# First h tile only centred, its scale moved into the weights; a gather and half an output moved forward

## The edit

The first tile (sample 0, first 128 rows) is no longer normalized: ScalarE writes relu(x - mean) as soon as the mean is known. Its scale, which is per row, goes into the weights that meet that tile: the copy of the transposed adjacency's first half multiplies by it (VectorE), and a second one-hot matrix holds it in place of 1. GpSimd multiplies the tile's row sum by it. The second half of the transposed adjacency lies in a bank of its own and is copied back by ScalarE. Separately, GpSimd gathers the hub columns of sample 2 before it rounds the first g tile of sample 1, not after, and VectorE makes the first half of the output of sample 1's second tile ahead of the last two residuals. The order of TensorE's steps is as it was.

```diff
+        def raw_bank(k):
+            return ps_ring[RAW_UNITS[k]][:, 1]          # RAW_UNITS = (2, 1)
+        first_scale = scalehot[:, QUAD:QUAD + 1]
...
 GpSimd
+            pool.memset(scalehot[:, :], 0.0).then_inc(s_cleared, 1)
+            def centred_total():
+                n, k = CENTRED
+                pool.wait_ge(s_norm, 1)
+                pool.wait_ge(s_h[n][k], 1)
+                link(pool.tensor_scalar(h_sum[:, k, n:n + 1], centred_sum[:, :], first_scale, None, ALU.mult))
...
+            centred_total()
             bound()
...
             set_hubs_f32(0, hubs[0])
+            gather(pool, pool.tensor_copy, hubs[2], 2)
             g_high(1, 0)
-            gather(pool, pool.tensor_copy, hubs[2], 2)
...
 ScalarE
+            def h_centred(n, k):
+                act.wait_ge(s_centre, 1)
+                nc.scalar.activation(h_f32[:, n, k], x_sb[:, n, k], ACT.Relu, bias=minus_mean[:, 0:1], scale=1.0,
+                                     accum_out=centred_sum[:, 0:1]).then_inc(s_h[n][k], 1)
+            def weights_raw_back(k):
+                act.wait_ge(w_raw_transposed, 1)
+                nc.scalar.activation(w_raw[:, k], raw_bank(k)[:, k * S:(k + 1) * S], ACT.Copy
+                                     ).then_inc(w_raw_ready[k], 1)
...
             std_dev(0, 0)
-            h_tile(0, 0)
+            h_centred(0, 0)
+            weights_raw_back(1)
...
 VectorE
-                V.tensor_copy(w_raw[:, :, :].rearrange("p k s -> p (k s)"), ps_ring[2][:, 1]).then_inc(w_raw_ready, 1)
+                dve.wait_ge(s_norm, 1)
+                V.tensor_scalar(w_raw[:, k], raw_bank(k)[:, k * S:(k + 1) * S], first_scale, None, ALU.mult
+                                ).then_inc(w_raw_ready[k], 1)
...
-            norm(0, 0)
-            weights_raw_back()
+            centre(0, 0)                 # minus_mean = -mean
+            inverse_std(0, 0)
+            newton_a(0, 0)
+            newton_b(0, 0)
+            newton_c_centred(0, 0)       # the scale, into scalehot
+            weights_raw_back(0)
             row_max()
...
             output(1, 0)
+            output(1, 1, (0,))
             g_low(3, 0)
             g_low(3, 1)
-            output(1, 1)
+            output(1, 1, (1,))
...
 TensorE
-                        ins = nc.tensor.transpose(ps_ring[2][:, 1, at:at + P], adj_sb[:, m, k * P:(k + 1) * P],
+                        ins = nc.tensor.transpose(raw_bank(k)[:, at:at + P], adj_sb[:, m, k * P:(k + 1) * P],
...
+                        hot = scalehot if (n, k) == CENTRED else onehot
...
-                    pe.wait_ge(w_raw_ready, 1)
+                    pe.wait_ge(w_raw_ready[k], 1)
+                    if k == 0 and UNIT_OF["gemm1", n, m] in RAW_UNITS:
+                        pe.wait_ge(w_raw_ready[RAW_UNITS.index(UNIT_OF["gemm1", n, m])], 1)
```

More of the change, by code:

```diff
@@ L84, in adjacency_gnn_kernel @@
         onehot = sb("onehot", [P, 2 * 32])
+        scalehot = sb("scalehot", [P, 2 * 32])
+        minus_mean = sb("minus_mean", [P, 1])
+        centred_sum = sb("centred_sum", [P, 1])
         ramp = sb("ramp", [P, QUAD])
@@ L166, in adjacency_gnn_kernel @@
         w_raw_transposed = sem("w_raw_transposed")
-        w_raw_ready = sem("w_raw_ready")
+        w_raw_ready = [sem(f"w_raw_ready{k}") for k in range(KT)]
+        s_centre = sem("minus_mean_ready")
         x_in = [[[sem(f"x_in{n}_{k}_{hf}") for hf in range(NH if (n, k) == TILES[0] else 1)] for k in range(KT)]
@@ L200, in adjacency_gnn_kernel @@
         s_g = sem_per_tile("g_ready")
-        s_ghi = sem_per_tile("g_hi_ready")
-        s_glo = sem_per_tile("g_lo_ready")
+        s_ghi = sem_per_tile("g_hi_ready", 1)
+        s_glo = sem_per_tile("g_lo_ready", 1)
         s_gq = [sem(f"g_with_q_ready{k}") for k in range(KT)]
@@ L319, in adjacency_gnn_kernel @@
         PRODUCT1_RAW = (0,)
+        CENTRED = TILES[0]
+        RAW_UNITS = (2, UNIT_OF["gemm1", 0, 1])
+        def raw_bank(k):
+            return ps_ring[RAW_UNITS[k]][:, 1]
+        first_scale = scalehot[:, QUAD:QUAD + 1]
         def product1_scale(n, m):
@@ L390, in _ @@
             pool.memset(flags[:, :], 0.0).then_inc(s_cleared, 1)
-            pool.wait_ge(s_cleared, 4)
+            pool.wait_ge(s_cleared, 5)
             pool.memset(onehot[:, 32:33], 1.0).then_inc(consts, 1)
@@ L747, in identity @@
                 ci.link(V.transpose(ramp_t[:, :], ramp[:, :]))
-                dve.wait_ge(s_cleared, 4)
+                dve.wait_ge(s_cleared, 5)
                 for q in range(NQ):
@@ L764, in bias_copy, with weights_raw_back @@
                                 apply_absolute_value=True).then_inc(s_b1abs, 1)
-            def weights_raw_back():
+            def weights_raw_back(k):
                 dve.wait_ge(w_raw_transposed, 1)
-                V.tensor_copy(w_raw[:, :, :].rearrange("p k s -> p (k s)"), ps_ring[2][:, 1]).then_inc(w_raw_ready, 1)
+                dve.wait_ge(s_norm, 1)
+                V.tensor_scalar(w_raw[:, k], raw_bank(k)[:, k * S:(k + 1) * S], first_scale, None, ALU.mult
+                                ).then_inc(w_raw_ready[k], 1)
             def row_max():
@@ L837, in newton_b, with centre, newton_c_centred @@
                                         -0.5 * HS ** -2, ALU.mult, ALU.mult))
+            def centre(n, k):
+                dve.wait_ge(s_var, TURN[n, k] + 1)
+                V.tensor_scalar(minus_mean[:, 0:1], meanvar[:, n, k, 0:1], -1.0, None, ALU.mult).then_inc(s_centre, 1)
+            def newton_c_centred(n, k):
+                cn.reach()
+                dve.wait_ge(s_cleared, 5)
+                ins = V.tensor_scalar(first_scale, nrm[:, n, 2, k:k + 1], 1.5, nrm[:, n, 0, k:k + 1], ALU.add, ALU.mult)
+                ins.then_inc(s_norm, 1)
             def newton_c(n, k):
@@ L1158, in weights @@
                 pe.wait_ge(s_wscaled, KT)
-                pe.wait_ge(w_raw_ready, 1)
+                for ready in w_raw_ready:
+                    pe.wait_ge(ready, 1)
                 for k in range(KT):
@@ L1171, in colsum @@
                     for q in range(NQ):
-                        ins = MM(ps_cs[QUAD * q:QUAD * (q + 1), 0:QW], onehot[:, QUAD - n:2 * QUAD - n],
+                        hot = scalehot if (n, k) == CENTRED else onehot
+                        ins = MM(ps_cs[QUAD * q:QUAD * (q + 1), 0:QW], hot[:, QUAD - n:2 * QUAD - n],
                                  h_f32[:, n, k, q * QW:(q + 1) * QW],
```

## The program it belongs to

```python
h = maximum(layernorm(x, axis=-1), 0)          # x: (32, 256, 1024), per row of 1024
# _construct_adj(h): hubs = the 8 runners-up of the 1024 column means of h;
# each node is joined to the hubs, and each hub to all nodes
def gc(x, A, W, b):
    return einsum('bij,bjh->bih', A / A.sum(2, keepdims=True), x @ W.T + b)
y = relu(gc(swapaxes(h, 1, 2), A, adj, b1))
y = gc(y, A, adj, b2)                          # both layers use the same 256x256 adj as W
return x + swapaxes(y, 1, 2)
```

## The kernel as it stood

| What | Value |
|---|---|
| Time, median of 3 runs | 71.28 us (70.99 to 71.62) |
| Profiled execution, its own time | 71.73 us |
| Its span on the slowest core (all cores) | 69.8 us (68.7 to 69.8) |
| TensorE matmul busy | 60.8 us, 87% |
| VectorE busy | 53.5 us, 77% |
| ScalarE busy | 46.1 us, 66% |
| GpSimd busy | 35.2 us, 50% |
| TensorE's share of the chain that ended last | 53% |
| VectorE idle before the hub sum of sample 2 (43.24 us), ended by GpSimd's gather 2 | 0.75 us |
| Last store (ScalarE's queue), issue to landing | 4.1 us |
| Whole-tile stores, median to landing | 3.2 us |

### Its profile

One profiled execution on the slowest core, in us unless ns is written; L12 is line 12 of the kernel. 1 busy time (PEld: TensorE's weight loads), 2 busy tenths in 40 slices (PEclk: granted clock), 3 DMA queues, 4 the chain that ended last, 5 costly groups with the idle time before them and its releaser, 6 DMA issues.

```text
span 69.8 us, 1206 instructions; the slowest of 8 cores (68.7 to 69.8 us)
## 1 busy us (share of the span) xinstructions
PE 60.8 (87%) x306; PEld 30.7 (44%) x306; DVE 53.5 (77%) x155; ACT 46.1 (66%) x91; POOL 35.2 (50%) x107
## 2 busy tenths in 40 slices
PE   1998099999999999999999999997999999999000
PEld 1897084444354243574444444441443444446000
DVE  4766269899997988079988995999999699996200
ACT  0701600793999869959489899999999999300000
POOL 5000000736799799999996087099927925000000
PEclk9999999999999999999999999999999999999999
DMA  0787999997100000000000000000703910999840
GB/s 1 274 147 215 298 324 326 328 321 267 56 0 9 0 0 0 0 0 0 0 9 0 0 0 0 0 0 0 296 14 124 396 80 5 380 375 317 302 132 23
DMA packets 3170, 8.77 MB, mean 126 GB/s; under 512 B 340, under 2 KB 856, under 8 KB 3160
## 3 DMA queue, kind: packets, MB, share of 16 engines
q1 hardware_dynamic: 3008, 8.52, 36.1%
q10 hardware_dynamic: 152, 0.13, 0.6%
HBM read 4.46 MB, written 4.19 MB: 124 GB/s over the span
## 4 chain that ended last, share of the span: by engine, by line
PE 53%; ACT 11%; DMA 10%; issue 8%; DVE 5%; POOL 3%; ACTq 1%; SPq 1%; POOLq 0%; DVEq 0%
PE ps_ring L1239 23%; PE ps_ring L1209 21%; DMA adj_sb<-adj 10%; PE ps_cs L1173 6%; ACT g_f L617 3%; PE ps_ring L1283 2%; ACT fv L569 2%; POOL g_split L490 1%; ACT h_split L590 1%; DVE bq L898 1%; ACT g_f L602 1%; POOL hub_p L336 1%; SPq L349 1%; ACT gt L635 1%; ACT hub_p L672 1%
## 5 line engine op out<-in xcount | busy, mean ns | idle before, releaser
L1239 PE MATMUL ps_ring<-g_split,w_t 128*128 128x512 f16 (+1 forms) x78 | 15.9, 363 | 0.4 <-POOL g_split L490 0.4
L584 ACT ACTIVATE h_f<-x_sb,nmr,rstd 128x1024 f32<-128x1024 f32 x8 | 9.9, 1238 | 2.4 <-DVE nmr L846 1.7
L1239 PEld LDWEIGHTS ps_ring<-g_split,w_t 128*128 128x128 f16 x78 | 7.5, 98 | 8.9 <-issue 1.2
L965 DVE SCALAR_TENSOR_TENSOR h_f<-ps_ring,sc,x_sb 128x512 f32<-128x512 f32 (+1 forms) x16 | 10.6, 706 | 0.8 <-PE ps_ring L1239 0.6
L809 DVE BATCH_NORM_STATS2 stats<-x_sb 128x6 f32<-128x512 f32 x16 | 10.7, 677 | 0.7 <-DMA x_sb<-x 0.6
L1209 PE MATMUL ps_ring<-h_split,w_t 128*128 128x512 f16 x48 | 10.5, 379 | 0.0
L457 POOL TENSOR_TENSOR h_split<-h_f,h_split 128x1024 f16<-128x1024 f32 x4 | 8.4, 2126 | 0.2
L954 DVE SCALAR_TENSOR_TENSOR g_split<-g_f,q,g_split 128x1024 f16<-128x1024 f32 x6 | 7.5, 1276 | 0.7 <-ACT g_split L643 0.7
L617 ACT ACTIVATE g_f<-g_f,bq,sc 128x1024 f32<-128x1024 f32 x6 | 7.4, 1231 | 0.2 <-DVE bq L898 0.2
L1209 PE MATMUL ps_ring<-h_f,w_t 128*128 128x512 f32 x16 | 7.4, 605 | 0.0
L575 ACT ACTIVATE std<-meanvar,eps_t 128x1 f32<-128x1 f32 x8 | 2.3, 292 | 7.6 <-DVE meanvar L814 7.5
(11 more groups left out here) (123 smaller groups left out, 93.4 us busy)
## 6 DMA issues: line engine op xcount, KB each, us to landing
x_sb<-x SPq DMA_DIRECT2D x7, 512.0 KB, 11.2
out<-h_f SPq DMA_DIRECT2D x6, 512.0 KB, 3.2
out<-h_f SPq DMA_DIRECT2D x3, 256.0 KB, 3.7
x_sb<-x SPq DMA_DIRECT2D x2, 256.0 KB, 3.2
adj_sb<-adj SPq DMA_DIRECT2D x1, 256.0 KB, 6.9
out<-h_f SPq DMA_DIRECT2D x1, 128.0 KB, 3.6
out<-h_f ACTq DMA_DIRECT2D x1, 128.0 KB, 4.1
bias_rows<-b ACTq DMA_DIRECT2D x2, 1.0 KB
```

The source lines that it names most:

```text
L584: nc.scalar.activation(h_f32[:, n, k], x_sb[:, n, k], ACT.Relu, bias=nmr[:, n, k:k + 1], scale=rstd[:, n, k:k + 1], accum_out=h_sum[:, k, ...
L965: V.scalar_tensor_tensor(result[:, n, m, cols], place(n, m, cols), sc2[:, m:m + 1], x_sb[:, n, m, cols], ALU.mult, ALU.add).then_inc(s_o[n ...
L1239: ins = MM(place(n, m, cols), w[:, m * P:(m + 1) * P], src[:, cols], start=z == 0, stop=z == len(terms) - 1)
```

## Timing with the edit

The kernel now needs 0.74% less time.

| | before | after |
|---|---|---|
| Time, median of 12 runs each | 71.36 us (70.99 to 71.86) | 70.89 us (70.77 to 71.30) |
| Ratio to before | | 0.9926 (95% interval 0.9903 to 0.995) |
| Profiled execution, its own time | 71.73 us | 70.77 us |
| Span of the slowest core (all cores) | 69.8 us (68.7 to 69.8) | 69.0 us (68.0 to 69.0) |
| First product to second product of sample 1, slowest core | 48.72 - 10.57 = 38.15 us | 47.98 - 9.79 = 38.19 us |

By the ratio the kernel became 0.74% faster, about half a microsecond (the medians differ by 0.47 us). The few runs in which the cores of one die ran slower at a lower granted clock, or that were over 1.5% above the fastest, are left out of all ratios and averages here.

The account below looks back on a forecast made before the run. The kernel was taken as bound by where TensorE's first product starts, the few holes behind it and the stores after its last product. Sum: 71.28 - 0.0 - 0.1 - 0.2 = 71.0 us, range 70.4 to 71.6.

Parts of the forecast that it names:

- the middle: Before the second product of sample 1: gather 2 ahead of the rounding cuts TensorE's 0.40 us hole by 0.1 us.
- the end: Last stores: half output fills VectorE's 0.73 us wait, two stores leave about 0.7 us earlier, gaining 0.2 us.
- The start: Up to the first product: operands ready sooner, perhaps at 9.7 us, but TensorE's warming passes stay, so 0.0 us.
- What was said of gather 3: Before sample 1's second product: gather 3's extra microsecond (2.05 us against 1.04) falls under the residual at 45.90 us.

Follow-up runs that it names:

- start alone: The kernel before with only the centred h, the scaled weights and the scaled one-hot, gather and output as before; ratio 0.9997.
- start and gather: The whole change without the half output: centred h with its weights, and gather 2 ahead of the rounding, against the kernel before; ratio 1.0003.

## Looking back

### Why the prediction was right in its total and wrong in two of its terms

The forecast was 71.0 us, within 1%, and 70.89 us were measured, a ratio of 0.9926. That the total fits is partly luck: the saving was forecast at 0.3 us and is about 0.5, and the 0.1 us that the middle failed to give hid a part of what the end gave beyond its estimate. The main cause is the half output of sample 1's second tile, made in a hole of VectorE of 0.73 us ahead of the last two residuals. It lets the stores behind it leave about 0.7 us earlier, so the DMA engines have less left to do when the last store is issued: 0.49 MB of packets start after it, where it was 0.58 MB. Three measurements carry this. Without the half output the rest of the change is worth nothing (1.0003). With only the half output, and two waits for long-finished work that keep the later outputs on time, the kernel has the whole gain (0.9932, against 0.9926). And with the half output in place but three stores held back to about their old times, the gain is gone (0.9986), although VectorE works as early as in the change.

The last step, from fewer bytes to an earlier end, is only in part shown. With the three stores held back, all stores had still landed 3.79 us after the last issue, as with the change (3.74), and what came late was VectorE's closing instruction, 0.78 us after SyncE's. VectorE's, which follows a branch over code that these runs did not need, is the later of the two on 63 of the 80 cores of the ten profiles. On all 80 it starts 0.98 to 1.56 us after an 8 KB packet of an instruction queue has ended, while its distance from the last landing runs from -0.26 to 1.54 us. So the span seems to end, on most cores, with program code that is fetched among the stores; no kernel here tests it.

**The start, forecast at 0.0 us, was 0.0 us on the slowest core.** The argument was that ten warming passes of TensorE stand between the adjacency's transposes and the first product, and that the copied weights are ready before they end. After the change the copy ends at 9.01 us and the product begins at 9.79. The start alone gave 0.9997. One thing was missed, since only the slowest core was read: on some cores the first product did wait for h. In four profiles of kernels without the centred start such a wait is listed on 4 of 32 cores, 0.63, 0.19, 0.77 and 0.83 us; in six with it on none of 48. Over 32 cores that is an estimate of 2.42 / 32 = 0.08 us a core. The time, which goes by the slowest core, did not show it, but the average core did, and more of it: its span, over all runs, was 0.07 us shorter than before with the start alone, 0.18 us with start and gather, and with the half output 0.63 us with the start against 0.33 us without (each with a standard error of 0.04 to 0.07 us). Where the rest of that comes from is open.

**The middle, forecast at 0.1 us, gave nothing.** The step that failed is that taking gather 2 ahead of the rounding brings the residuals of sample 1 about 0.6 us sooner. The gather came up against the copy of its own product on VectorE and waited 0.56 us, the rounding behind it ended later, and the residual waited 0.46 us for the rounding: the second residual begins 2.83 us ahead of sample 1's second product, where it was 2.82. TensorE's hole went from 0.40 to 0.44 us; over all profiles it is 0.43 to 0.45 us with the gather ahead and 0.40 to 0.42 us without. What was said of gather 3 holds: it is long (2.08 us) because it stands still under a residual. The chain of waits of the kernel after, 43 to 49 us (start, length in us, what), shows it:

```profile
44.68 0.72 POOL hub_p L348 x6
45.40 1.02 issue
46.42 0.09 POOL hub_p L348
46.51 0.03 issue
46.54 0.06 POOL hub_p L348
...
46.82 1.02 POOL g_split L510 x8
```

In this chain the gather stands still for 1.02 us. By the timeline it is the sixth copy that does: it lasts from 45.26 to 46.48 us, and the seventh starts at 46.42 us; the residual on VectorE ran from 45.15 to 46.43 us. The eight hub columns set at 46.82 us, beside outputs that VectorE makes from PSUM and one operand in SBUF, took 1.02 us without such a stop. The Trainium skill, page "SBUF — State Buffer", section "SBUF: two separate sides", says that a VectorE instruction with two SBUF inputs and a GpSimd instruction that reads SBUF exclude each other for the whole instruction. The residual reads two tiles in SBUF, and the 1.02 us in this trace agree.

**The end, forecast at 0.2 us, gave about 0.5 us.** The direction and the 0.7 us by which the stores leave earlier were right; the term was mis-sized. Counted from the last issue, three whole-tile stores moved, not two (from 6.58, 5.26 and 3.88 us ahead to 7.26, 5.94 and 4.57), and a half-tile store with them (3.22 to 3.56). The stretch behind the last issue shrank from 4.77 to 4.22 us on average over the cores. Averaged over the six kernels with the half output and its stores free it is 4.36 us, over the four without it or with the stores held 4.83. The estimate of 0.2 us had been read from one core's last store (4.1 us to landing there), which after the change still takes 4.0 us on the slowest core; on average over the cores it went from 4.20 to 3.74 us. The mean over the cores and the DMA share in the windows before the end are the better gauges. The Trainium skill, page "DMA: Bandwidth & Descriptors", section "Issuing engines are not separate DMA queues", says that transfers issued from different engines run on the same 16 DMA engines and interleave. That agrees here: the last store goes out on ScalarE's queue, all others on SyncE's, and with SyncE's issued earlier ScalarE's lands 3.74 us after its issue and not 4.20.

**What stays open.** Two variants with the half output gained less: the half output alone (0.9958) and the half output with the gather (0.9987, not clear of no gain). Their average core did gain, 0.33 and 0.34 us, as much as the stretch behind the last issue shrank (0.27 and 0.31 us); with the gather the slowest core, which makes the time, gained only 0.1 to 0.15 us. In both VectorE began the first output of sample 3 about 0.35 us later. Two waits for long-finished work, early in VectorE's list, removed that delay without the start and gave 0.9932; what sets the delay is not shown. That the delay explains the smaller gain is not shown: the intervals of 0.9932 and 0.9958 overlap, and a kernel in which the same store was delayed by 0.16 us still had 0.9937.

### What to carry to other kernels

Where the program ends in stores and the DMA engines are full in the last microseconds, look for the stretch just before in which they idle (59 GB/s here) and for the engine that holds a finished tile back there; half an output in a hole of that engine moved bytes into it and was worth more to the slowest core than the rebuilt start. Before an instruction is moved ahead on an in-order engine, check when its own input is ready: the wait may only change places. Read a start on all cores, not only on the slowest, and do not compare the slowest cores of two profiles without a look at when their inputs landed.

### What the runs showed that was not expected

- The profile lists VectorE's 0.57 us of idle time before that output as a wait for TensorE, yet two waits for long-finished work, added some 50 us earlier in the list, cut it to 0.23 us. A releaser that the profile infers is not proof.
- Issuing a store takes SyncE 0.33 us, but its last one took 1.43 to 2.25 us over the cores before and 1.53 to 2.08 us after. Full DMA engines alone do not explain it: with three stores held back it took 0.44 to 0.47 us on five of the eight cores, on one of them at a DMA share of 1.02.
- An early first product is not kept. On a core where it began at 8.41 us, TensorE waited 0.55 us for the second h tile and reached sample 1's second product 38.85 us later, where most cores need about 38.2.
